# The pair sums of the expert search move from VectorE to GpSimd, tile by tile; two casts become reductions, and the shift follows the products

## The chip, the cores and the metric

The kernel runs on one core of one Trainium2 chip. The time is that of the device for one execution, in microseconds (us). A core has five engines: TensorE (PE, matrix products), VectorE (DVE), ScalarE (ACT), GpSimd (POOL) and SyncE (SP, which only issues transfers here).

## What is computed

The input is 2 sequences of 4096 rows of 256. A first part, which the change doesn't touch, is an attention-like layer with normalisation; it gives `x1`. The second part is a layer of experts that are looked up by product keys, for each of the 8192 rows:

```python
q = (x @ Wq + bq).reshape(B, S, 8, 64)               # x: normalised x1
q1, q2 = q[..., :32], q[..., 32:]
s1, s2 = einsum('bshd,nd->bshn', q1, K1), einsum('bshd,nd->bshn', q2, K2)   # 64 scores each
v1, i1 = top_k(s1, 10);  v2, i2 = top_k(s2, 10)
all_scores  = v1[..., :, None] + v2[..., None, :]    # 10 x 10 sums of pairs
all_indices = i1[..., :, None] * 64 + i2[..., None, :]
vals, best = top_k(all_scores, 10)
expert_idx = take_along_axis(all_indices, best)
scores = softmax(vals)
h = gelu(x . W_down[expert_idx]) * scores
out = sum over heads and the 10 experts of h * W_up[expert_idx]
x = x + layernorm(out)
```

## The kernel before

The first phase (attention) takes the first fifth of the span or so. The second, `experts_phase`, works on 32 chunks of 256 rows, each as two tiles (t = 0, 1) of 128 rows, one row per partition. It gathers no experts. It computes the products of all rows with all 4096 reachable experts on TensorE, applies Gelu, multiplies by a dense matrix of gates that is zero where an expert isn't chosen, and multiplies by `W_up`. The matrix of gates is itself made by TensorE from one-hot matrices of the chosen indices.

All five engines run programs of their own, written out by hand, that wait on semaphores. Each is a loop over rounds `m` from -3 to 32, software-pipelined: in round `m` TensorE does the expert products of chunk `m`, VectorE searches for chunk `m + 2` and makes the one-hots of chunk `m + 1`. The order within a round is fixed in the code.

**VectorE** in a round, in order: moments of chunk m+3 (`moments_in`, L1508), `decode` of m+1, for each tile the two sorts of lists (`lists_first`, `lists_rest`, L1481 to L1500: 16 lists of 64 scores, the best 16 with places, in `val` and `idx`), `pair_sums` (L1519, into `cand`), for each tile `pairs_top` (L1530 to L1546: the best 10 of 27 candidate sums of each of 8 heads, in `top` with places in `pos`), `shift` (L1576: the best minus their maximum, for the softmax), `mask` (L1552 and L1560: the places are cast to f16, and compared with the 27 numbers of candidates), `product` (L1569: the comparison's result times the candidates' expert numbers `cid`), `onehots_r` for blocks 0 and 1 (L1412, L1417, L1419), `onehots_q` for 2 (L1398), the moments of the output (`finish`), `onehots_q` for 3, `onehots_r` for 2, `norm_out`, `onehots_r` for 3, `soften`.

**GpSimd** in a round: `root` (L1004, L1007: the root of a variance), then 16 steps p. A step has `mix` (L1023: Gelu's result times gates, in place in `hid`), in some steps another item, and in steps 0 to 12 a part of the one-hots (`onehots`, L1038). The other items are `add_input` at step 0, `low_x` at 1, `norm_in` at 2, `low_gates` at `AT_GLO` = 5 (L1046), and `numbers` and `pair_numbers` at `AT_CID` = 10 (L1054, L1055, L1064, L1067: the expert numbers of the 27 candidates).

**TensorE** in a round: for 16 steps `down` (L1198: 12 products of 256 columns) and, three steps later, `up` (L1209: 8 products, which need `mix` of that step). `hid` has four buffers and the bank of `down` two. At step 16 come the transposes of chunk m+3, then the last three `up`, the queries of m+3 (L1173), `sum_picks` (L1146, needs `product`), `scores` (L1183), `turn_picks`, and four blocks of `gate_matrix` (L1123). Each needs its blocks of one-hots: block 2 the third `onehots_r`, block 3 the fourth.

**ScalarE** applies Gelu to each `down` (L1349, `gelu`) and copies the gates (L1244). Transfers are all issued by SyncE.

`PAIRS` lists the 27 of 100 pairs that can be among the best ten, as five blocks (first a, number of a, number of b, place): `[(0, 1, 10, 0), (1, 1, 5, 10), (2, 1, 3, 15), (3, 2, 2, 18), (5, 5, 1, 22)]`. For 8 heads of one tile these are 80, 40, 24, 32 and 40 sums per partition; the kernel before adds for both tiles (16 heads) at once, 160, 80, 48, 64 and 80.

## Time and profile before

| | |
|---|---|
| median of 3 runs | 3562.35 us (3560.73 to 3564.18) |
| the profiled execution | 3565.71 us, its span 3563.9 us |
| busy share | TensorE 89%, VectorE 87%, ScalarE 59%, GpSimd 54% |
| mean granted TensorE clock | 0.891 of full speed |
| HBM traffic | 94 GB/s over the span |

The span is from the first to the last instruction. Times in rows of a timeline are us from the span's start. A busy share is an average over stages that are limited by different things, so the rows below are of one round of the second phase, from 2037 to 2120 us; the round before and after look the same. Line numbers (L1023) are those of the kernel before.

### The profile page before, as it was taken

What the parts mean: (1) busy time and instruction counts of PE and PEld (TensorE: products, weight loads), DVE (VectorE), ACT (ScalarE), POOL (GpSimd) and SP (SyncE); (2) the same over time, 40 slices, a digit from 0 to 9 for tenths busy, and PEclk for the clock granted to TensorE, in tenths of its full rate; (3) what the DMA queues carried; (4) which work ended last, traced back from release to release, by engine and by line L of the source; (5) the groups of instructions that cost most, each with busy time, mean ns of one, the idle gap of its engine ahead of it and who ended that gap; (6) DMA issues with size and microseconds to landing.
All of it is one profiled execution on the core that took longest, in us unless ns stands there. A gap on an engine that the chain in (4) does not pass through costs nothing. (4 is left out here: it accounts for less than half of the span.)

```text
span 3563.9 us, 91251 instructions
## 1 busy us (share of the span) xinstructions
PE 3177.3 (89%) x31284; PEld 2733.0 (77%) x31284; DVE 3086.5 (87%) x15020; ACT 2120.2 (59%) x4411; POOL 1935.4 (54%) x1758
## 2 busy tenths in 40 slices
PE   5999999972599999999999999999999999999988
PEld 3666666642488888888888888888888888888878
DVE  5666666656999999999999999999999999999971
ACT  3444444422666666666666766666666666766662
POOL 1333333333466666556556666666556656666664
PEclk9999999986699988988888999889998888999988
DMA  2111111103333333333333333333333333333332
GB/s 64 48 54 54 54 54 54 42 30 133 141 117 117 116 105 114 122 105 105 105 105 118 125 119 119 117 108 105 124 112 105 105 105 115 124 124 117 114 117 95
DMA packets 132328, 356.85 MB, mean 100 GB/s; under 512 B 13865, under 2 KB 61609, under 8 KB 129452
## 3 DMA queue, kind: packets, MB, share of 16 engines
q1 hardware_dynamic: 131868, 351.03, 30.3%
q8 instruction: 251, 4.11, 0.5%
q14 instruction: 209, 1.71, 0.2%
HBM read 309.01 MB, written 25.17 MB: 94 GB/s over the span
## 5 line engine op out<-in xcount | busy, mean ns | idle before, releaser
L1209 PE MATMUL b_ps_a<-b_wup,b_hid 128*128 128x256 f32 x4096 | 955.8, 379 | 1.5 <-POOL b_hid L1023 1.5
L1198 PE MATMUL b_ps_h<-b_xT_hi,b_wd_split 128*128 128x256 f32 x4096 | 931.9, 311 | 22.7 <-ACT b_hid L1349 22.5
L1209 PEld LDWEIGHTS b_ps_a<-b_wup,b_hid 128*128 128x128 f32 x4096 | 744.3, 190 | 85.7 <-POOL b_hid L1023 1.7
L1023 POOL TENSOR_TENSOR b_hid<-b_hid,b_gates 128x512 f32<-128x512 f32 x512 | 661.9, 1295 | 197.8 <-ACT b_hid L1349 197.8
L1198 PEld LDWEIGHTS b_ps_h<-b_xT_hi,b_wd_split 128*128 128x128 f32 x4096 | 703.5, 200 | 38.3 <-issue 27.9
L1328 ACT ACTIVATE b_ohq<-b_q_no,b_minus_qid 80x128 f16<-80x128 f16 x2048 | 648.7, 391 | 1.0
L1004 POOL TENSOR_SCALAR b_rstd<-b_mv 128x2 f32<-128x2 f32 x64 | 136.4, 2131 | 860.8 <-DVE b_mv L1388 860.8
L1123 PE MATMUL b_ps_s<-b_ohr,b_ohq 80*128 80x32 f16 x16384 | 452.6, 185 | 167.1 <-issue 125.5
L1198 PE MATMUL b_ps_h<-b_xT_lo,b_wd_split 128*128 128x256 f32 x2048 | 596.9, 291 | 0.0
L1123 PEld LDWEIGHTS b_ps_s<-b_ohr,b_ohq 80*128 80x128 f16 x16384 | 443.8, 102 | 176.0 <-issue 132.3
L1349 ACT ACTIVATE b_hid<-b_ps_h 128x512 f32<-128x512 f32 x512 | 303.8, 593 | 371.5 <-PE b_ps_h L1198 371.3
L1038 POOL TENSOR_TENSOR b_ohq<-b_qT 80x640 f16<-80x640 f16 (+1 forms) x416 | 519.8, 1250 | 0.0
L1244 ACT ACTIVATE b_gates<-b_ps_s 128x512 f32<-128x512 f32 x512 | 298.1, 595 | 245.8 <-PE b_ps_s L1123 243.9
L1198 PEld LDWEIGHTS b_ps_h<-b_xT_lo,b_wd_split 128*128 128x128 f32 x2048 | 412.0, 201 | 9.9
L1336 ACT ACTIVATE b_ohq<-b_ohq,b_one 80x1024 f16<-80x1024 f16 x256 | 291.6, 1139 | 0.1
L1398 DVE TENSOR_TENSOR b_ohq<-b_qid,b_q_no 80x8192 f16<-80x8192 f16 x64 | 284.0, 4438 | 0.2 <-issue 0.2
L240 POOL TENSOR_TENSOR a_ret<-a_prod 128x512 f32<-128x512 f32 x64 | 84.9, 1327 | 329.7 <-DVE a_prod L618 329.7
L1519 DVE TENSOR_TENSOR b_cand<-b_val 128x80 f32<-128x80 f32 (+3 forms) x160 | 219.6, 1435 | 2.9
L1485 DVE FIND_INDEX8 b_idx<-b_val,b_score 128x8 uint16<-128x64 f32 x1024 | 200.4, 218 | 0.0
L1500 DVE FIND_INDEX8 b_idx<-b_val,b_score 128x8 uint16<-128x64 f32 x1024 | 200.4, 219 | 0.0
L1492 DVE MATCH_REPLACE8 b_score<-b_val,b_score 128x64 f32<-128x64 f32 x1024 | 199.8, 209 | 0.0
L480 ACT COPY a_carry<-a_ps_c 32x512 f32<-32x512 f32 x128 | 68.0, 576 | 216.9 <-PE a_ps_c L336 216.7
(192 smaller groups left out, 5508.8 us busy)
## 6 DMA issues: line engine op xcount, KB each, us to landing
b_wd_split<-wd_parts SPq DMA_DIRECT2D x512, 512.0 KB, 3.8
a_keysh<-a_key SPq DMA_DIRECT2D x16, 896.0 KB, 5.4
a_x<-in_x SPq DMA_DIRECT2D x16, 512.0 KB, 4.9
x_between<-a_y SPq DMA_DIRECT2D x16, 512.0 KB, 3.2
b_x<-x_between SPq DMA_DIRECT2D x32, 256.0 KB, 2.7
wd_parts<-b_wd_split SPq DMA_DIRECT2D x16, 512.0 KB, 2.9
b_x1t<-x_between SPq DMA_DIRECT2D x32, 256.0 KB, 5.5
out<-b_y SPq DMA_DIRECT2D x32, 256.0 KB, 5.6
```

The lines of the kernel that those rows point to most:

```text
L1023: G.tensor_tensor(hid[:, p % 4, :, :], hid[:, p % 4, :, :], gates[:, 2 * p:2 * p + 2, :], ALU.mult).then_inc(mix_done, 1)
L1038: G.tensor_tensor(ohq[:, tok, :].rearrange("p n (a b) -> p n a b", a=16), oh16[:, tok, :].unsqueeze(3).to_broadcast(shape), oh8[:, tok, :] ...
L1123: mm = T.matmul(bank[:, n * NR:(n + 1) * NR], ohq[:, tok, :], ohr[:, b % 2, tok - b * BLK, part, :], start=part == 0, stop=part == 1)
L1198: mm = T.matmul(hbank[p % 2][:, j * C:(j + 1) * C], a, c, start=i == 0, stop=i == len(parts) - 1)
L1209: mm = T.matmul(abank[:, t * D:(t + 1) * D], hid[:, p % 4, j, t * P:(t + 1) * P], wup[:, 2 * p + j, :], start=p == 0 and j == 0 and t == 0 ...
L1244: S.mul(gates[:, :, g * GROUP:(g + 1) * GROUP], sbank[fills["gates", m, g] % 3][:, :].rearrange("p (n r) -> p r n", r=NR), 1.0 / GATE_SCAL ...
L1328: op = S.activation(ohq[:, BLK + i, :], q_no[0:SLOTS, :], ACT.Abs, bias=minus_qid[:, i:i + 1])
L1336: S.activation(rows, rows, ACT.Relu, bias=one[:, :], scale=-1.0).then_inc(ohq_act_done, 1)
L1349: S.activation(hid[:, p % 4, :, :], hbank[p % 2][:, :].rearrange("p (j c) -> p j c", j=2), ACT.Gelu).then_inc(gelu_done, 1)
L1398: V.tensor_tensor(ohq[:, tok, :].rearrange("p n (q s) -> p n q s", s=2), qid[:, tok, :].unsqueeze(2).to_broadcast(shape), q_no[0:SLOTS, :] ...
L1485: op = V.max_index(idx[:, t, l, 0:8], val[:, t, l, 0:8], src(l))
L1519: op = V.tensor_tensor(cand[:, :, off:off + na * nb].rearrange("p h (a b) -> p h a b", a=na), v[:, :, 0, a0:a0 + na].unsqueeze(3).to_broad ...
```

## The change

The pair sums leave VectorE. A new `pair_sums(m, t)` on GpSimd makes them for one tile at a time, so in ten instructions and not five, after `mix` of steps 7 (tile 0) and 10 (tile 1). There is no wait between its five instructions; ahead of them it waits for the tile's lists and for the last use of `cand`. `pairs_top` of a tile waits for the sums of that tile alone (`cand_done` becomes one semaphore per tile). `numbers` and `pair_numbers` go from step 10 to 12, and `low_gates` from 5 to 4. On VectorE, `mask` casts the places of the chosen pairs (u16 to f16) by a maximum over a last axis of one element in place of a copy, and `shift` comes after `product`, no longer ahead of `mask`.

```diff
@@ -34,7 +34,8 @@
 AT_GATES = 1
 POOL_PARTS = 13
 WIDE = 3
-AT_GLO, AT_CID = 5, 10
+AT_GLO, AT_CID = 4, 12
+AT_SUMS = (7, 10)
 ACT_PARTS = 8
 NQ_ACT = NQ
 
@@ -879,7 +880,8 @@
     wd_out = [sem(f"b_wd_out{i}") for i in range(WD_SLOTS)]
 
     half_set, xT_lo_done, wd_lo_done, mix_done, res_done = (sem(f"b_{n}") for n in ("half", "xT_lo", "wd_lo", "mix", "res"))
-    ohq_pool_done, cid_done, glo_done = (sem(f"b_{n}") for n in ("ohq_pool", "cid", "glo"))
+    ohq_pool_done, cid_done, glo_done, ids_done = (sem(f"b_{n}") for n in ("ohq_pool", "cid", "glo", "ids"))
+    cand_done = [sem(f"b_cand{i}") for i in range(NT)]
     eps_done = [sem(f"b_eps{i}") for i in range(2)]
     rstd_done = [sem(f"b_rstd{i}") for i in range(2)]
 
@@ -888,7 +890,7 @@
     norm_done = [sem(f"b_norm{i}") for i in range(2)]
     lists_done = [sem(f"b_lists{i}") for i in range(NT)]
     pairs_done = [sem(f"b_pairs{i}") for i in range(NT)]
-    ids_done, cand_done, posf_done, mask_done, picks_done = (sem(f"b_{n}") for n in ("ids", "cand", "posf", "mask", "picks"))
+    posf_done, mask_done, picks_done = (sem(f"b_{n}") for n in ("posf", "mask", "picks"))
     shift_done, gsum_done, grecip_done, gate_done = (sem(f"b_{n}") for n in ("shift", "gsum", "grecip", "gate"))
     q_no_done, eid_done, fields_done, qid_done, id16_done, oh16_done = (
         sem(f"b_{n}") for n in ("q_no", "eid", "fields", "qid", "id16", "oh16"))
@@ -1045,6 +1047,17 @@
                 pool.wait_ge(ohr_lo_done, BLOCKS * m)
             G.tensor_tensor(glo[:, :, :], twice(gateT[:, :]), ghi[:, :, :], ALU.subtract).then_inc(glo_done, 1)
 
+        def pair_sums(m, t):
+            v = val[:, t, :, :].rearrange("p (h s) k -> p h s k", s=2)
+            pool.wait_ge(lists_done[t], 5 * (m + 1))
+            if m:
+                pool.wait_ge(pairs_done[t], 5 * m)
+            for a0, na, nb, off in PAIRS:
+                op = G.tensor_tensor(cand[:, t * HEADS:(t + 1) * HEADS, off:off + na * nb].rearrange("p h (a b) -> p h a b", a=na),
+                                     v[:, :, 0, a0:a0 + na].unsqueeze(3).to_broadcast([P, HEADS, na, nb]),
+                                     v[:, :, 1, 0:nb].unsqueeze(2).to_broadcast([P, HEADS, na, nb]), ALU.add)
+            op.then_inc(cand_done[t], 1)
+
         def numbers(m):
             i = idx[:, :, :, 0:TOPK].rearrange("p t (h s) k -> p h s k t", s=2)
             pool.wait_ge(lists_done[0], 5 * (m + 1))
@@ -1085,6 +1098,9 @@
                     norm_in(m + 3)
                 if p == AT_GLO and has(m + 1):
                     low_gates(m + 1)
+                for t in range(NT):
+                    if p == AT_SUMS[t] and has(m + 2):
+                        pair_sums(m + 2, t)
                 if p == AT_CID and has(m + 2):
                     numbers(m + 2)
                     pair_numbers(m + 2)
@@ -1473,7 +1489,7 @@
             src = lambda l: score[:, t, l, :]
             dve.wait_ge(score_done, 4 * m + 3 + t)
             if m:
-                dve.wait_ge(cand_done, m)
+                dve.wait_ge(cand_done[t], m)
                 dve.wait_ge(shift_done, m)
                 dve.wait_ge(posf_done, m)
                 dve.wait_ge(ids_done, m)
@@ -1509,23 +1525,11 @@
             op.then_inc(stats_done[0], 1)
             aggregate(0, m)
 
-        def pair_sums(m):
-            v = val[:, :, :, :].rearrange("p t (h s) k -> p (t h) s k", s=2)
-            dve.wait_ge(lists_done[0], 5 * (m + 1))
-            dve.wait_ge(lists_done[1], 5 * (m + 1))
-            if m:
-                dve.wait_ge(pairs_done[1], 5 * m)
-            for a0, na, nb, off in PAIRS:
-                op = V.tensor_tensor(cand[:, :, off:off + na * nb].rearrange("p h (a b) -> p h a b", a=na),
-                                     v[:, :, 0, a0:a0 + na].unsqueeze(3).to_broadcast([P, NT * HEADS, na, nb]),
-                                     v[:, :, 1, 0:nb].unsqueeze(2).to_broadcast([P, NT * HEADS, na, nb]), ALU.add)
-            op.then_inc(cand_done, 1)
-
         def pairs_top(m, t):
             src = lambda h: cand[:, t * HEADS + h, :]
             vals = lambda h: top[:, t * HEADS + h, :]
             ids = lambda h: pos[:, t * HEADS + h, :]
-            dve.wait_ge(cand_done, m + 1)
+            dve.wait_ge(cand_done[t], m + 1)
             for h in range(HEADS):
                 op = V.max(vals(h)[:, 0:8], src(h))
             op.then_inc(pairs_done[t], 1)
@@ -1549,8 +1553,9 @@
         def mask(m):
             dve.wait_ge(pairs_done[NT - 1], 5 * (m + 1))
             for t in range(NT):
-                op = V.tensor_copy(posf[:, :, t].rearrange("p (h k) -> p h k", h=HEADS),
-                                   pos[:, t * HEADS:(t + 1) * HEADS, 0:TOPK])
+
+                op = V.tensor_reduce(posf[:, :, t].rearrange("p (h k) -> p h k", h=HEADS),
+                                     pos[:, t * HEADS:(t + 1) * HEADS, 0:TOPK].unsqueeze(3), AX.X, ALU.max)
             op.then_inc(posf_done, 1)
             dve.wait_ge(posf_done, m + 1)
             if m:
@@ -1599,13 +1604,11 @@
                 lists_rest(m + 2, 0)
                 lists_first(m + 2, 1)
                 lists_rest(m + 2, 1)
-                pair_sums(m + 2)
                 pairs_top(m + 2, 0)
                 pairs_top(m + 2, 1)
+                mask(m + 2)
+                product(m + 2)
                 shift(m + 2)
-                mask(m + 2)
-            if has(m + 2):
-                product(m + 2)
             if has(m + 1):
                 onehots_r(m + 1, 0)
             if has(m + 1):
```

## Rows read from the trace of the kernel before

**Rows 1.** The page, part 1: busy time, share of the span and instructions of each engine

```profile
PE 3177.3 (89%) x31284; PEld 2733.0 (77%) x31284; DVE 3086.5 (87%) x15020; ACT 2120.2 (59%) x4411; POOL 1935.4 (54%) x1758
```

**Rows 2.** Windows: stretch, length, busy of PE, PEld, DVE, ACT, POOL, clock, DMA

```profile
2037.70:2082.70 45.00, 43.92 (x285) 40.97 (x284) 44.29 (x375) 35.95 (x90) 44.36 (x42) 1.00 0.48 153
2082.70:2113.60 30.90, 25.87 (x476) 22.91 (x475) 30.45 (x28) 16.75 (x28) 5.85 (x2) 0.80 0.23 78
```

**Rows 3.** Timeline of GpSimd: start, length, engine, line, operation, tiles, idle before

```profile
2037.69 1.31 POOL L1023 TENSOR_TENSOR b_hid<-b_hid,b_gates 128x512 f32<-128x512 f32 x1 [3.91 <-ACT b_hid L1349]
...
2063.39 1.29 POOL L1023 TENSOR_TENSOR b_hid<-b_hid,b_gates 128x512 f32<-128x512 f32 x1
...
2068.31 1.27 POOL L1023 TENSOR_TENSOR b_hid<-b_hid,b_gates 128x512 f32<-128x512 f32 x1
2069.67 0.46 POOL L1054 TENSOR_SCALAR b_id<-b_idx 128x160 f16<-128x160 uint16 x1
...
2070.93 1.40 POOL L1064 TENSOR_TENSOR b_cid<-b_id 128x160 f16<-128x160 f16 x5
...
2072.59 1.26 POOL L1038 TENSOR_TENSOR b_ohq<-b_qT 80x640 f16<-80x640 f16 x1
...
2078.51 2.53 POOL L1023 TENSOR_TENSOR b_hid<-b_hid,b_gates 128x512 f32<-128x512 f32 x2
2081.36 1.27 POOL L1023 TENSOR_TENSOR b_hid<-b_hid,b_gates 128x512 f32<-128x512 f32 x1 [0.32 <-ACT b_hid L1349]
```

**Rows 4.** Timeline of VectorE in the same round

```profile
2063.57 7.06 DVE L1519 TENSOR_TENSOR b_cand<-b_val 128x160 f32<-128x160 f32 x5
...
2082.17 0.63 DVE L1576 TENSOR_TENSOR b_gate<-b_val 128x160 f32<-128x160 f32 x1
...
2083.08 2.41 DVE L1560 TENSOR_TENSOR b_score<-b_posf,b_pair_no 128x4320 f16<-128x4320 f16 x1
...
2087.84 1.22 DVE L1412 TENSOR_TENSOR b_ohr<-b_rid,b_q_no 80x2048 f16<-80x2048 f16 x1
...
2112.92 0.31 DVE L1582 TENSOR_REDUCE b_gsum<-b_gate 128x16 f32<-128x160 f32 x1
```

**Rows 5.** Timeline of VectorE in the second round, without `mix` on GpSimd

```profile
916.45 1.17 DVE L1519 TENSOR_TENSOR b_cand<-b_val 128x160 f32<-128x160 f32 x5
```

**Rows 6.** Groups by form and an instruction's lengths (ns, least/median/most), all rounds

```profile
L1519 DVE TENSOR_TENSOR b_cand<-b_val 128x160 f32<-128x160 f32 x32 | 191.3, 5980 | 2.9
...
L1576 DVE TENSOR_TENSOR b_gate<-b_val x32: 324/612/949, 866.8 to 3397.2; 128x160 f32<-128x160 f32 x32
```

**Rows 7.** Timeline of both engines in the round of chunk 29

```profile
3397.18 0.32 DVE L1576 TENSOR_TENSOR b_gate<-b_val 128x160 f32<-128x160 f32 x1
...
3397.77 2.41 DVE L1560 TENSOR_TENSOR b_score<-b_posf,b_pair_no 128x4320 f16<-128x4320 f16 x1
3398.75 2.56 POOL L1023 TENSOR_TENSOR b_hid<-b_hid,b_gates 128x512 f32<-128x512 f32 x1 [1.88 <-ACT b_hid L1349]
...
3400.21 3.36 DVE L1569 TENSOR_TENSOR b_score<-b_score,b_cid 128x4320 f16<-128x4320 f16 x1
```

**Rows 8.** Timeline of both engines at the output's variance

```profile
2100.42 4.39 DVE L1398 TENSOR_TENSOR b_ohq<-b_qid,b_q_no 80x8192 f16<-80x8192 f16 x1
...
2100.59 4.29 POOL L1004 TENSOR_SCALAR b_rstd<-b_mv 128x2 f32<-128x2 f32 x1 [17.97 <-DVE b_mv L1388]
```

**Rows 9.** Groups of GpSimd by form: count, busy us, mean ns, idle before

```profile
L1064 POOL TENSOR_TENSOR b_cid<-b_id 128x32 f16<-128x32 f16 x64 | 14.7, 251 | 0.0
L1064 POOL TENSOR_TENSOR b_cid<-b_id 128x160 f16<-128x160 f16 x32 | 14.7, 459 | 2.7
```

**Rows 10.** Timeline of TensorE behind the last `down`

```profile
2082.65 5.34 PE L1209 MATMUL b_ps_a<-b_wup,b_hid 128*128 128x256 f32 x24
...
2108.56 3.57 PE L1123 MATMUL b_ps_s<-b_ohr,b_ohq 80*128 80x32 f16 x128 [2.73 <-issue]
2113.10 3.57 PE L1123 MATMUL b_ps_s<-b_ohr,b_ohq 80*128 80x32 f16 x128 [0.97 <-issue]
```

## The prediction

> **What bounds the kernel now.** I read the page first. VectorE and TensorE are both near nine tenths busy and GpSimd at 54% [rows 1], which names no bound. So I took one chunk of the second phase (32 chunks of about 82 us), and split it with the window table at the points where GpSimd starts and stops [rows 2]. In the first stretch, 45 us, GpSimd is busy 44.36, TensorE 43.92 at a granted clock of 1.00, and VectorE 44.29. In the second, 31 us, VectorE alone is full (30.45 of 30.90). The 6 us that are left of the period are TensorE's last gate block (3.57, [rows 10]) and its first down product. The chain of work is thus: GpSimd (level with TensorE) in the first stretch, VectorE in the second, then TensorE's last gate block and the first down product, which let GpSimd start again.
>
> The timeline of GpSimd [rows 3] shows the first stretch as one string of instructions without holes, from 2037.69 to 2082.63, except 0.32 ahead of the last `mix`, which waits for its Gelu. The instruction after `mix(10)` is `numbers`, the first with a hole (0.09) before it.
>
> VectorE in the same stretch [rows 4]: lists end at 2063.5, and the five pair sums take 7.06. They need 1.17 when GpSimd is not in a string [rows 5]. They end at 2070.63, 1.05 after `mix(10)`; the mean of the first of the five is 5980 ns over the 32 chunks [rows 6]. So nearly 6 us of each chunk's pair sums is VectorE waiting for GpSimd. That wait does not set the end, though: VectorE comes to `shift` at 2082.17, and that takes 0.63 where 0.32 is its own length in chunk 29 [rows 7]. It ends at 2082.80, just after GpSimd's last `mix`. The median over 32 chunks is 612 ns [rows 6], so this is the rule. Even without the pair sums VectorE would only wait longer there.
>
> Two more places show that the two engines shut each other out for f16 work also. In chunk 29 `mix` takes 2.56 while the 2.41 us compare of `mask` runs, and `product` behind it takes 3.36 in place of 2.41 [rows 7]. GpSimd's small `root` takes 4.29 under a 4.39 us compare [rows 8]. The sum of both engines' work on the shared path sets the period.
>
> The Trainium skill ("SBUF — State Buffer", section "SBUF: two separate sides") says that VectorE instructions with two SBUF inputs and GpSimd instructions exclude each other for a whole instruction, whichever starts first. The trace agrees on the exclusion. If it also meant a hand-over after each instruction, the first pair sum would have waited at most the 1.3 us of one `mix`; it waited through five instructions, from the `mix` at 2063.39 to the one at 2068.31 [rows 3].
>
> **The change, part by part.** I follow the chunk of [rows 3, 4].
>
> *GpSimd gains the pair sums.* Ten instructions on 432 elements per partition (80, 40, 24, 32, 40, twice). The nearest rows are the six of `pair_numbers`, which add on exactly 432 elements too: from 2070.93 to 2072.59, 1.66 us [rows 3]. Their 160 and 32 element forms are 459 and 251 ns [rows 9], 1.63 ns per element, which leaves (1.66 − 0.70)/6 = 0.16 fixed. For f32, `mix` goes every 1.24 us with 512 elements when back to back, (1.24 − 0.16)/512 = 2.1 ns. So S = 10 × 0.16 + 432 × 2.1 ns = 2.50 us. From below, fixed costs alone, 1.6. From above, every instruction alone: the 0.25 of the 32 element form [rows 9] and some 0.02 more for its size and type, and a hole of 0.09 before each as before `numbers`: 10 × 0.36 = 3.6, about 3.7. I take 2.50, since `pair_numbers` is the same kind of instruction in a row without holes.
>
> *Where it lies.* In a string without holes all of it moves GpSimd's end, less the 0.32 of Gelu wait that it fills: + 2.18, from 2082.63 to 2084.81. It costs TensorE little: `up(13)` starts behind four transposes at 2082.65 and its `mix` ends at 2079.8 now, 2082.3 then; `up(15)` starts about 2086.2 (last third of the 24 products, [rows 10]) and needs 2084.8. `numbers` goes from behind `mix(10)` to behind `mix(12)`; it is the same 3.0 us, ends at about 2080, and `product` comes later. `low_gates`, one place earlier, is read by the one-hots behind `product` only; nothing. No DMA moves and SP's queue waits for none of these.
>
> *VectorE loses the pair sums* (1.2 of work, 5.9 of waiting). `pairs_top(0)` can start at 2063.6, as tile 0's sums stand behind `mix(7)`, which ends 1.2 (one `onehots`) ahead of the `mix` at 2063.39, and end at 2062.2 + 1.25. It takes 5.7 (half of 2070.63 to 2082.17). `pairs_top(1)` must wait: the sums of tile 1 stand behind `mix(10)` and end at 2069.6 + 2.5 = 2072.1. It ends at 2077.9: 4.2 ahead of now. Behind it stand `mask`, `product`, `shift`, and the next chunk's one-hots.
>
> *The casts as maxima.* The two casts fill the 0.28 from `shift`'s end to the compare's start; a reduction of 160 to 16 elements takes 0.31 [rows 4], so 0.2 to 0.3 each. They read one input and end at about 2078.4, under GpSimd's string, where they cost nothing, nor would they at double. Without that cover the end would move by their 0.5.
>
> *The compare of `mask` takes over the wait.* It is ready at 2078.4. The last hole, ahead of `pair_numbers`, lies 1.35 behind the end of the `mix` ahead of `numbers` [rows 3]. That is `mix(12)` then; it ends at 2077.5 now (the `mix` at 2078.51, less one short `onehots`), at 2077.5 − 3.0 for `numbers` + 2.5 = 2077.0 then. So the hole is at 2078.4 too. If the compare misses it, it waits 6 us, to GpSimd's end at 2084.8. If it catches it, the rest of GpSimd's string and its end move by the same 2.41, and only `product` is left behind it: the same sum, as the two engines' work adds up either way. TensorE's `up(13)` would then be 2.1 late, still under its 2.73 below. I need not choose.
>
> *From GpSimd's end to the first `onehots_r`* (L1412). Now 2087.84 − 2082.63 = 5.21. Then: the compare begins 0.15 ahead of the recorded end (`shift` ended 2082.80 with 0.32 of its own), compare and product take 4.76 to the next start [rows 4], and `shift` 0.32 less the 0.08 by which neighbours overlap: −0.15 + 4.76 + 0.24 = 4.85. Saved: 0.36.
>
> *Sum per chunk*: 2.50 − 0.32 − 0.36 = + 1.82. What follows L1412 is full on VectorE up to `onehots_r(3)`, for which TensorE waits already (2.73 and 0.97, [rows 10]; the transposes and `up`s ahead of it have that to spare), so it goes on whole.
>
> 29 chunks (0 to 28) go like this one: + 53. In chunk 29 GpSimd waits for Gelu more [rows 7]; I put + 1. The two first rounds have no `mix`; there VectorE saves the 1.17 of [rows 5] each: − 2.3. That is + 51.5. The profiled execution took 3565.7 (span 3563.9), 3.4 above the median of the runs. So 3565.7 + 51.5 − 3.4 = **3614 us**, 1.4% slower.
>
> **The rivals.**
> *A. The work slides under (faster).* The compare and product of `mask` run beside the `mix`es, because f16 compares need nothing that GpSimd holds. For it: no trace row has a VectorE f16 instruction ready during the long string. Then L1412 starts about 2083.5, 4.3 earlier, and TensorE's last two blocks could come up to 2.73 + 0.97 = 3.7 earlier, and the chunk with them: − 110, 3452 us. It decides when `product` ends ahead of GpSimd's last `mix`. Against it: [rows 7, 8]. Chance 0.07.
> *B. Nothing to measure.* The pair sums cost under 0.9 us on GpSimd (then 0.9 − 0.68 = 0.2 per chunk, + 6 us in all), or TensorE's pace hides them. The fixed costs alone are 1.6, and the hole that they can fill is 0.32. Time 3562 to 3569, chance 0.05.
> *C. The sums cost twice (slower by more).* Small f32 sums with broadcast operands may be slower than `mix` and `pair_numbers` tell. With S = 5 the period grows by 4.3: + 125 in all, 3686. Against it: `pair_numbers` has broadcast operands too. Chance 0.06.
> *D. A hand-over after each instruction (slower by more).* Compare and product (4.8) and `shift` lie inside the string and push the last `mix`es, and the one-hots behind them alternate with these, 1.2 at a time. `mix(15)` then ends at about 2092.6, `up(15)` near 2094.3 and not 2088.0: 6.3 later, less 2.73 of slack, 3.6 per chunk, + 104 in all, 3665. For it: in chunk 29 a waiting `mix` came in between compare and product [rows 7]. Against it: five instructions of GpSimd's string let nobody in [rows 3, 4]. Chance 0.04. The Trainium skill's sentence named above, read as such a hand-over, would make this the expected case.
> *Forecast*: chance 0.78.
>
> **How the numbers follow.** S = 1.6 gives 0.92 per chunk, + 25 (3588); S = 3.7 gives 3.02, + 86 (3648). An S of fixed costs alone is unlikely, so the low end is S = 2.0 (3599) and 4 us below; the high end is S = 3.7 and a step towards C and D: 3595 to 3655. That leaves out A to D (0.22) but a part of C and D. Differences under 0.2% (7 us) can't be told from none: faster 0.07, same 0.05, slower 0.88.
>
> **What would show it.** In the changed trace: the compare of `mask`, or `product` behind it, at 8 to 9 us in place of 2.41, ending behind GpSimd's last `mix`; no VectorE wait ahead of its list work, but some 2.8 idle ahead of `pairs_top(1)`; GpSimd's stretch from first to last `mix` at 47.1 in place of 44.94 with no Gelu wait in it; TensorE's wait ahead of the third gate block at about 4.5. The prediction is wrong if compare and product both run inside the string without moving it (A), if the ten sums don't take 1.6 to 3.7, or if the string breaks up (D).

## The result and the profile after

The changed kernel takes 3597.75 us (median of 4 runs, 3597.01 to 3600.05). The kernel before takes 3561.54 on the same chip (3560.12 to 3564.18). The ratio is 1.0102, with a 95% interval of 1.0084 to 1.0119: 1% slower. The forecast was 3614 with 3595 to 3655 around it, so the direction and the range held, and the size was too large by two fifths: + 36 measured, + 51.5 forecast. The profiled execution took 3600.05, its span 3598.3.

The busy times on the page, for [rows 1]:

```profile
PE 3189.2 (89%) x31284; PEld 2737.5 (76%) x31284; DVE 3001.3 (83%) x14860; ACT 2120.7 (59%) x4411; POOL 2068.6 (57%) x2078
```

VectorE has 85 us less: 32 × 1.17 = 37 of it is work. The rest is the balance of waiting that is booked as busy, less at the pair sums and more at `product`. GpSimd has 133 us more, 32 × 2.27 = 73 of it the sums, the rest mostly waiting. TensorE has 12 more for the same 31284 products.

The lengths of one instruction (ns, least/median/most, first and last start, forms): `mix`, then `product`, the compare of `mask`, and the reductions that stand where the casts stood.

```profile
L1025 POOL TENSOR_TENSOR b_hid<-b_hid,b_gates x512: 1252/1284/5441, 962.1 to 3584.9; 128x512 f32<-128x512 f32 x171
...
L1574 DVE TENSOR_TENSOR b_score<-b_score,b_cid x32: 2407/6835/6846, 867.4 to 3430.5; 128x4320 f16<-128x4320 f16 x32
L1565 DVE TENSOR_TENSOR b_score<-b_posf,b_pair_no x32: 2407/2623/2632, 865.0 to 3426.6; 128x4320 f16<-128x4320 f16 x32
L1557 DVE TENSOR_REDUCE b_posf<-b_picked x64: 233/242/250, 864.5 to 3426.4; 128x80 f16<-128x80 uint16 x64
```

The first row is the best ruler for a round. Its first and last start lie 2622.8 apart; for the kernel before they are 2585.5 apart (965.0 to 3550.5). That is + 37.3 over the rounds with experts, 1.29 for each of the 29 that the forecast counted. (Up to the first `mix` of chunk 29, at 3355.08 before and 3388.61 now, it is 36.4, 1.26 each; the other 0.9 lies behind it, where the forecast had put + 1.) I use this distance, "the loop", for every kernel below, since the profiled execution may start some microseconds earlier or later (the first `mix` came between 953.9 and 966.9 in the thirteen kernels). In the second row, `product` has a median of 6.84 us where its own work is 2.41: the wait has landed there. The forecast named compare or `product` as the place.

One round, GpSimd's timeline (start, length, engine, line, operation, tiles), for [rows 3]:

```profile
2073.63 1.20 POOL L1056 TENSOR_TENSOR b_cand<-b_val 128x80 f32<-128x80 f32 x5
2074.76 1.28 POOL L1040 TENSOR_TENSOR b_ohq<-b_qT 80x640 f16<-80x640 f16 x1
...
2082.15 1.21 POOL L1056 TENSOR_TENSOR b_cand<-b_val 128x80 f32<-128x80 f32 x5
2083.29 1.29 POOL L1040 TENSOR_TENSOR b_ohq<-b_qT 80x640 f16<-80x640 f16 x1
...
2088.39 0.34 POOL L1067 TENSOR_SCALAR b_id<-b_idx 128x160 f16<-128x160 uint16 x1
2088.80 0.66 POOL L1068 TENSOR_SCALAR b_id<-b_idx 128x160 f16<-128x160 uint16 x1
2089.54 3.56 POOL L1077 TENSOR_TENSOR b_cid<-b_id 128x160 f16<-128x160 f16 x5
2093.07 0.33 POOL L1080 TENSOR_TENSOR b_cid<-b_id 128x80 f16<-128x80 f16 x1
2093.36 1.04 POOL L1040 TENSOR_TENSOR b_ohq<-b_qT 80x512 f16<-80x512 f16 x1
2094.36 3.70 POOL L1025 TENSOR_TENSOR b_hid<-b_hid,b_gates 128x512 f32<-128x512 f32 x3
```

and VectorE's in the same round, for [rows 4]:

```profile
2083.40 0.63 DVE L1534 MAX8 b_val<-b_cand 128x8 f32<-128x27 f32 x6 [2.76 <-POOL b_cand L1056]
...
2089.21 0.39 DVE L1557 TENSOR_REDUCE b_posf<-b_picked 128x80 f16<-128x80 uint16 x2
2089.64 2.62 DVE L1565 TENSOR_TENSOR b_score<-b_posf,b_pair_no 128x4320 f16<-128x4320 f16 x1
2093.50 6.83 DVE L1574 TENSOR_TENSOR b_score<-b_score,b_cid 128x4320 f16<-128x4320 f16 x1 [1.24 <-POOL b_cid L1080]
2100.26 0.31 DVE L1581 TENSOR_TENSOR b_gate<-b_val 128x160 f32<-128x160 f32 x1
2100.49 1.21 DVE L1428 TENSOR_TENSOR b_ohr<-b_rid,b_q_no 80x2048 f16<-80x2048 f16 x1
```

Five things are to be seen.

1. The ten sums take 1.13 and 1.14 us from start to next start (2073.63 to 2074.76, 2082.15 to 2083.29): S = 2.27.
2. `pairs_top(1)` waits 2.76 for its sums. VectorE waits again behind it, at `product`, so nothing shows that this one costs time.
3. The compare is ready at 2089.64, 0.10 after `pair_numbers` began, so the recorded hole ahead of `pair_numbers` has passed. It still gets in, 0.21 later (2.62 for its own 2.41), ahead of the second of the six short instructions, where no hole is recorded. The first five go from 1.40 [rows 3] to 3.56. So the compare caught GpSimd's string, and the string moved.
4. `product` waits 1.24 for `cid`. It then stands behind `onehots` and three `mix`es, and ends at 2100.33. GpSimd's end is 2098.06.
5. The first `onehots_r` begins 2.43 after GpSimd's end, where it was 5.21, since only `product` is left there.

The sum for this round: GpSimd's stretch, from its first `mix` at 2049.15 to its end, is 48.91 in place of 44.94, + 3.97; the tail up to the first `onehots_r` is 2.78 shorter; together + 1.19. Rounds differ by some tenths, and the mean is the 1.29 above.

TensorE's timeline, for [rows 10]: the last three `up`, and the third block of gates.

```profile
2095.67 5.45 PE L1225 MATMUL b_ps_a<-b_wup,b_hid 128*128 128x256 f32 x24 [1.40 <-POOL b_hid L1025]
...
2121.20 3.58 PE L1139 MATMUL b_ps_s<-b_ohr,b_ohq 80*128 80x32 f16 x128 [2.27 <-issue]
```

TensorE now waits 1.40 for `mix(13)`, which is new, and 2.27 ahead of the third block in place of 2.73. The windows (length, then busy of PE, PEld, DVE, ACT, POOL, clock, DMA share, GB/s), for [rows 2]:

```profile
2049.15:2098.10 48.95, 47.20 (x298) 43.76 (x298) 44.17 (x371) 37.16 (x92) 48.67 (x52) 0.99 0.51 160
2098.10:2125.60 27.50, 23.08 (x445) 20.34 (x444) 27.19 (x23) 15.55 (x26) 5.85 (x2) 0.80 0.14 55
```

GpSimd fills the first stretch (48.67 of 48.95) and VectorE the second (27.19 of 27.50), as before. The first has grown and the second has shrunk by less.

### The profile page after: what moved, and what is told of

Its sections match the earlier page's. It is cut to its first block, busy times and chain, and to the rows that moved or that the text cites. A ratio compares the mean times of both kernels' runs of the same rounds, so it can differ in the third digit from the quotient of the medians.

```text
span 3598.3 us, 91441 instructions
## 1 busy us (share of the span) xinstructions
PE 3189.2 (89%) x31284; PEld 2737.5 (76%) x31284; DVE 3001.3 (83%) x14860; ACT 2120.7 (59%) x4411; POOL 2068.6 (57%) x2078
## 4 chain that ended last, share of the span: by engine, by line
POOL 31%; PE 23%; issue 17%; DVE 4%; ACT 4%; POOLq 0%; DVEq 0%; ACTq 0%
POOL b_hid L1025 11%; POOL b_ohq L1040 10%; PE b_ps_s L1139 10%; PE b_ps_a L1225 5%; PE b_ps_s L1199 3%; PE b_ps_s L1189 3%; POOL b_cid L1077 3%; PE b_ps_m L1162 2%; POOL b_cand L1056 2%; POOL b_x L1030 2%; POOL b_y L1014 1%; ACT L1322 1%; POOL b_glo L1048 1%; ACT b_gates L1260 1%; ACT L1319 1%
## 5 line engine op out<-in xcount | busy, mean ns | idle before, releaser
L1225 PE MATMUL b_ps_a<-b_wup,b_hid 128*128 128x256 f32 x4096 | 958.7, 379 | 42.2 <-POOL b_hid L1025 42.2
L1574 DVE TENSOR_TENSOR b_score<-b_score,b_cid 128x4320 f16<-128x4320 f16 x32 | 209.6, 6548 | 37.6 <-POOL b_cid L1080 37.5
L1303 ACT ACTIVATE b_qT<-b_ps_s,b_bq 128x256 f32<-128x256 f32 x128 | 53.7, 471 | 252.0 <-PE b_ps_s L1189 252.0
```

The lines of the kernel that those rows point to most:

```text
L1225: mm = T.matmul(abank[:, t * D:(t + 1) * D], hid[:, p % 4, j, t * P:(t + 1) * P], wup[:, 2 * p + j, :], start=p == 0 and j == 0 and t == 0 ...
L1574: V.tensor_tensor(w4, w4, cid[:, :, :, :].rearrange("p h c t -> p h (c t)").unsqueeze(2).to_broadcast([P, HEADS, TOPK, NPAIR * NT]), ALU.m ...
```

## The experiments

All are timed against the kernel before on the same chip. Diffs are against the changed kernel unless said otherwise. The loops are those of one profiled execution each, and the executions of one kernel lie up to 11 us apart (experiment 2), so a difference of a few us between two loops is not told from none by itself.

**1. Only the sums move.** Casts, and the place of `shift`, as in the kernel before; the new steps of `numbers` and `low_gates` stay.

```
-                op = V.tensor_reduce(posf[...], pos[...].unsqueeze(3), AX.X, ALU.max)
+                op = V.tensor_copy(posf[...], pos[...])
...
+                shift(m + 2)
                 mask(m + 2)
                 product(m + 2)
-                shift(m + 2)
```

> The move of the sums to GpSimd alone, with its new places in the steps: the casts are copies and shift comes ahead of mask, as in the kernel before. If the work of both engines on the shared path sets the period, this is the whole loss: shift catches the last hole ahead of pair_numbers, the compare then finds the string closed and waits to GpSimd's end, and a round is 0.2 to 0.5 us longer than in the changed kernel (3603 to 3612 us). If the casts as copies can't run beside GpSimd's string, they end behind its last mix, at the upper end of this. Rival (the reductions and the new order are what costs, the sums are free): a time near the kernel before, 3562.

3585.75, ratio 1.0077 (1.0061 to 1.0094); its loop is 2614.6. The move of the sums alone is thus most of the loss. What was expected of the rest had the wrong sign: without it the kernel is not slower but a little faster (0.25% by the ratios, whose intervals overlap, and 8.2 us by the loops). The compare did not find the string closed behind `shift`. Both engines' timeline:

```profile
2080.19 0.66 POOL L1068 TENSOR_SCALAR b_id<-b_idx 128x160 f16<-128x160 uint16 x1
...
2080.61 0.33 DVE L1581 TENSOR_TENSOR b_gate<-b_val 128x160 f32<-128x160 f32 x1
2080.85 0.60 DVE L1557 CAST b_posf<-b_picked 128x80 f16<-128x80 uint16 x2
...
2081.49 2.45 DVE L1565 TENSOR_TENSOR b_score<-b_posf,b_pair_no 128x4320 f16<-128x4320 f16 x1
...
2084.89 6.84 DVE L1574 TENSOR_TENSOR b_score<-b_score,b_cid 128x4320 f16<-128x4320 f16 x1 [0.95 <-POOL b_cid L1080]
```

`shift` gets in at the end of `numbers` at its own length, 0.33. In the changed kernel it stands behind `product`, on the path.

**2. All but the sums.** The kernel before, with the reductions and the order `mask`, `product`, `shift`.

```
-                op = V.tensor_copy(posf[...], pos[...])
+                op = V.tensor_reduce(posf[...], pos[...].unsqueeze(3), AX.X, ALU.max)
...
-                shift(m + 2)
                 mask(m + 2)
-            if has(m + 2):
                 product(m + 2)
+                shift(m + 2)
```

> The kernel before with the casts as reductions and shift behind product; the sums stay on VectorE. Mask is ready about when GpSimd's last mix ends (2082.6 in the round of the prediction), the first onehots_r starts 0.2 us earlier: 29 x 0.2 = 6 us faster than before, 3556. Rival (a reduction is dear, or the order costs): slower than before by 10 us or more.

3550.46, 0.9975 (0.9965 to 0.9984); loop 2578.6, 0.24 us a round less than before. In the kernel before, the casts stand behind `shift`, and so behind GpSimd's end; here nothing that waits stands ahead of the reductions, and the 0.28 us that the casts took between `shift` and the compare is gone. So on its own this part of the change brings 9 us (6 to 12), and the move of the sums, on top of it, costs more than the 36 us that the changed kernel loses.

**3. The hole missed?** `numbers` one step earlier, so that the compare comes after `pair_numbers`.

```
-AT_GLO, AT_CID = 4, 12
+AT_GLO, AT_CID = 4, 11
```

> The changed kernel with numbers and pair_numbers at step 11 and not 12, so that the last hole in GpSimd's string passes some 2 us before the compare of mask is ready. The compare then waits to GpSimd's end (a compare of 8 to 9 us), the last mixes are 2.2 us earlier and TensorE's ups are no longer late. Both branches gave the same sum in the prediction: 0.26 us per round longer than the changed kernel, + 8 us, 3605. Rival (the late ups are what costs in the changed kernel, not the shared path): some 1 us per round shorter, 3570 or less.

3596.2, 1.0108 (1.0091 to 1.0124); loop 2620.9, for 2622.8 in the changed kernel. Both engines:

```profile
2084.79 7.30 DVE L1565 TENSOR_TENSOR b_score<-b_posf,b_pair_no 128x4320 f16<-128x4320 f16 x1
2085.10 1.27 POOL L1025 TENSOR_TENSOR b_hid<-b_hid,b_gates 128x512 f32<-128x512 f32 x1
2086.33 1.04 POOL L1040 TENSOR_TENSOR b_ohq<-b_qT 80x512 f16<-80x512 f16 x1
2087.33 5.88 POOL L1025 TENSOR_TENSOR b_hid<-b_hid,b_gates 128x512 f32<-128x512 f32 x3
2092.13 3.35 DVE L1574 TENSOR_TENSOR b_score<-b_score,b_cid 128x4320 f16<-128x4320 f16 x1
```

The compare missed `pair_numbers`. Its own 2.41 end with the 7.30, so it began its work at 2089.7: five instructions had ended by then, counted with the `onehots` that ran when it came. It got in between two of the last three `mix`es, which take 5.88 where three take 3.70 in the changed kernel. GpSimd's stretch has the compare in it as before, and the time is the same. The prediction's two branches (the compare caught in the string, or behind it) were said to have one sum. This is a third place, it has that sum too, and no hole is recorded where it got in. The branch in which the compare waits to the string's end was not met in any run with thirteen parts and the sums on GpSimd, so the equal sum of the two branches is shown only for these two places.

**4. `numbers` earlier, in the kernel before.** This moves the only place with holes to where VectorE arrives with its pair sums, and so tests whether the 6 us wait of [rows 6] cost anything.

```
-AT_GLO, AT_CID = 5, 10
+AT_GLO, AT_CID = 5, 8
```

> The kernel before with numbers and pair_numbers at step 8 and not 10: the same work, but the hole in GpSimd's string comes 5 us earlier, about 1 us after VectorE is ready for its pair sums. Their first instruction should fall from 6.0 to about 1.3 us. If that wait was off the path, the saved 5 us come back as a longer shift ahead of GpSimd's last mixes, and the time is 0 to 18 us less than before (3544 to 3562). Rival (the wait of the pair sums is what bounds VectorE): near 4 us per round less, 3450.

3542.46, 0.9952 (0.9935 to 0.9968). The groups of the first pair sum, of the casts and of `shift` (count, busy, mean ns, idle before):

```profile
L1519 DVE TENSOR_TENSOR b_cand<-b_val 128x160 f32<-128x160 f32 x32 | 47.0, 1469 | 2.9
...
L1552 DVE CAST b_posf<-b_picked 128x80 f16<-128x80 uint16 x64 | 42.3, 706 | 0.0
...
L1576 DVE TENSOR_TENSOR b_gate<-b_val 128x160 f32<-128x160 f32 x32 | 82.9, 2590 | 1.1
```

and one round of both engines:

```profile
1659.57 3.97 DVE L1576 TENSOR_TENSOR b_gate<-b_val 128x160 f32<-128x160 f32 x1
1659.84 1.03 POOL L1038 TENSOR_TENSOR b_ohq<-b_qT 80x512 f16<-80x512 f16 x1
1660.84 2.51 POOL L1023 TENSOR_TENSOR b_hid<-b_hid,b_gates 128x512 f32<-128x512 f32 x2
1663.46 0.31 DVE L1552 CAST b_posf<-b_picked 128x80 f16<-128x80 uint16 x2
1663.64 1.27 POOL L1023 TENSOR_TENSOR b_hid<-b_hid,b_gates 128x512 f32<-128x512 f32 x1 [0.29 <-ACT b_hid L1349]
1663.81 3.37 DVE L1560 TENSOR_TENSOR b_score<-b_posf,b_pair_no 128x4320 f16<-128x4320 f16 x1
```

The first pair sum fell from 5980 to 1469 ns, 4.5 us a round, and the loop fell by 20.2 (2565.3), 0.7 us a round. The wait was cover, as the prediction held: taken away in one place, most of it came back in others. In 19 of the 30 rounds with `mix` it came back as in the one shown: `shift` waits to the pause ahead of GpSimd's last `mix` (3.84 to 3.98), and the compare behind it waits for that `mix`. In 10 rounds `shift` gets in after the instruction that is running (0.34 to 0.49), and the casts wait in its place:

```profile
2068.71 3.53 DVE L1552 CAST b_posf<-b_picked 128x80 f16<-128x80 uint16 x2
```

By the means of all 32 rounds, against the kernel before, `shift` is 1.98 longer (2.59), the two casts 1.01, the compare 0.54 and `product` 0.33. Together that is 3.9 of the 4.5, which leaves the 0.7 that the loop gained. The time lies 1.5 us under the range that was expected. The second kind of round shows that a cast waits for GpSimd.

**5. The sums of tile 0 made twice** (the first time into memory that is free then).

```
-            for a0, na, nb, off in PAIRS:
-                op = G.tensor_tensor(cand[...])
+            for to in ([] if t else [twin]) + [cand[...]]:
+                for a0, na, nb, off in PAIRS:
+                    op = G.tensor_tensor(to[...])
```

> The changed kernel, with the five sums of tile 0 done twice on GpSimd: once more into memory that is free at the time, as f16, and then as they are. That is 1.13 us more per round on GpSimd, as these five take in the changed kernel's trace. VectorE has room: tile 1's sums, for which it waits, move by the same. If GpSimd's sums lie on the path in full, a round is 1.1 us longer: + 32 us on the changed kernel, 3630, ratio to the kernel before 1.019. Rival (the loss of the changed kernel is in the waits around the sums, TensorE's late ups above all, and these give way): under + 10 us.

3631.09, 1.0197 (1.018 to 1.0214). The added five instructions take 1.14 us from start to next start in this trace too (2086.00 to 2087.14 in one round). The loop is 2651.6, 28.8 more than that of the changed kernel, 0.99 a round for 1.14 of added work.

**6. One block of sums of five.** The kernel leaves out the other four, so it picks other experts; the number and kind of all other instructions in a round stay.

```
+        G.memset(cand[:, :, :], 0.0)
...
-            for a0, na, nb, off in PAIRS:
+            for a0, na, nb, off in PAIRS[0:1]:
```

> The changed kernel, with one of the five sums of a tile alone on GpSimd (the 80 elements of the first row of pairs); the other 19 candidates keep what they had, so that the choice of experts is another. GpSimd has 2 x 0.84 = 1.7 us less per round, all else is as in the changed kernel. If its work is on the path in full: 49 us less than the changed kernel, 3549, ratio 0.9965, so that freeing VectorE of its 1.2 us and of the 6 us of waiting is worth next to nothing even when GpSimd pays only 0.6. Rival (VectorE's wait of the kernel before was worth several us per round and the sums' price ate it): 3500 or less.

3540.2, 0.9939 (0.9923 to 0.9956). The one sum left of a tile, and the instruction behind it:

```profile
2042.89 0.34 POOL L1057 TENSOR_TENSOR b_cand<-b_val 128x80 f32<-128x80 f32 x1
2043.18 1.27 POOL L1041 TENSOR_TENSOR b_ohq<-b_qT 80x640 f16<-80x640 f16 x1
```

From start to next start it takes 0.29, so two are 0.59 us a round, 1.7 of the 2.27 are gone, and the loop is 52.6 shorter, 1.81 a round. Experiments 5 and 6 stand on both sides of the changed kernel and change nothing else on the path but the length of the sums. The string sets the time nearly microsecond for microsecond (0.9 and 1.1 per us). The time is 9 us under the 3549 expected: with VectorE free of its pair sums and GpSimd paying 0.6 for them, the kernel is 0.6% faster than before.

**7. Room on GpSimd.** Experiment 2, with 7 of 13 parts of the one-hots on GpSimd. VectorE makes the other 29 rows of block 0 behind `shift`, in one more compare.

```
-POOL_PARTS = 13
+POOL_PARTS = 7
+POOL_TOK = 35
...
-            tok = slice(b * BLK, (b + 1) * BLK)
+            tok = slice(b * BLK if b else POOL_TOK, (b + 1) * BLK)
...
                 shift(m + 2)
+            if has(m + 1):
+                onehots_q(m + 1, 0)
```

> e2_rest_only with less of the one-hots of block 0 on GpSimd: 35 of 64 rows in 7 parts of 1.22 us in place of 13, and VectorE makes the other 29 by one compare (about 2.0 us, ahead of the first onehots_r). If the sum of both engines' work sets the period, it falls by 7.1 - 2.0 us of such work as far as TensorE's pace allows: GpSimd waits for Gelus from about step 10, VectorE gets compare and product in these holes, and the first onehots_r starts 2 us earlier: 60 us less than e2_rest_only, 3490. Rival (VectorE only comes in behind GpSimd's last mix whatever lies before it): + 2.0 per round, 3608.

3523.1, 0.989 (0.9873 to 0.9906). Both engines, and the window of a whole round:

```profile
2056.30 2.41 DVE L1562 TENSOR_TENSOR b_score<-b_posf,b_pair_no 128x4320 f16<-128x4320 f16 x1
2057.08 2.78 POOL L1024 TENSOR_TENSOR b_hid<-b_hid,b_gates 128x512 f32<-128x512 f32 x1 [1.88 <-ACT b_hid L1351]
2058.74 3.38 DVE L1571 TENSOR_TENSOR b_score<-b_score,b_cid 128x4320 f16<-128x4320 f16 x1
...
2063.36 2.08 DVE L1400 TENSOR_TENSOR b_ohq<-b_qid,b_q_no 80x3712 f16<-80x3712 f16 x1
```

```profile
2016.56:2097.60 81.04, 76.29 (x884) 70.34 (x884) 79.75 (x434) 55.73 (x124) 47.41 (x40) 0.89 0.36 115
```

Once the string has holes (GpSimd waits 1.88 for Gelu), compare and `product` go in between the `mix`es, and VectorE's next one-hots start 0.1 us behind GpSimd's end (2063.25). 2.1 us of new VectorE work a round are paid for and 1.2 a round are left over (2578.6 to 2544.5). VectorE is busy 79.75 of 81.04 and GpSimd 47.41. VectorE's share was as high in the kernel before (80.80 of 82.06, a window of the round of [rows 3]), but there some 6 us of it were the wait of the pair sums; here the first pair sum has a mean of 1374 ns, `product` of 3315 and `shift` of 1327, which is some 3 us of waiting in all. So VectorE is nearer to being the bound by its own work; that it is the bound was not tested. The gain is about half of the 60 us expected.

**8. Nine parts** (29 rows become 19, otherwise as 7).

> As e7_parts7, with 9 parts (45 rows) on GpSimd and 19 rows by VectorE (1.3 us). The holes come later, but VectorE has 0.7 us less behind them: 2.7 us less per round than e2_rest_only if compare and product still find holes, 3472; if they come too late for them, near e2_rest_only + 0.5 per round, 3565.

3592.12, 1.0083 (1.0067 to 1.01): slower than with thirteen parts and than with seven, and far from both times expected. Both engines:

```profile
2077.71 5.78 DVE L1521 TENSOR_TENSOR b_cand<-b_val 128x160 f32<-128x160 f32 x5
2079.91 2.52 POOL L1024 TENSOR_TENSOR b_hid<-b_hid,b_gates 128x512 f32<-128x512 f32 x2
2082.52 0.46 POOL L1055 TENSOR_SCALAR b_id<-b_idx 128x160 f16<-128x160 uint16 x1
```

VectorE's five pair sums wait until `numbers` here (5.78 for 1.17 of work, where seven parts have 1.90). It then reaches the compare at 2095.44, when GpSimd's last `mix` (2095.37) is already running. From the sums to the compare VectorE has next to no idle time, so nothing covers the wait of the sums, and it costs: 4.6 for the five sums beyond their work, 3.9 more than in 7, and the loop is 2.4 us a round longer than there. This is read from the trace; no run moves the place of `numbers` with nine parts. GpSimd has four parts of 1.22 less than before and VectorE one compare of 1.34 more (start to next start), so the work of the two together is 3.5 less a round, and the loop is longer (2614.1 for 2585.5). The rule that the sum of both engines' work sets the period holds only while the wait is covered.

**9 and 10. The change, with room.** 9 is the changed kernel with the edit of 7. 10 has the sums and `numbers` earlier as well:

```
-AT_GLO, AT_CID = 4, 12
-AT_SUMS = (7, 10)
+AT_GLO, AT_CID = 4, 10
+AT_SUMS = (6, 9)
```

> The changed kernel with 7 parts of one-hots on GpSimd and the 29 other rows by VectorE, as in e7_parts7; it differs from e7_parts7 by the move of the sums (and its steps). GpSimd idles 6.1 us per round in e7_parts7 while its mixes wait for Gelus, so the 2.3 us of sums should find room, and VectorE comes to the compare up to 2 us earlier; mixes 13 to 15 and the compare, product and one-hots then still take turns. 0 to 1.4 us less per round than e7_parts7: 3483 to 3523. Rival (GpSimd's sums are paid in full whatever room it has): + 2.3 per round, 3590.

> As e9_after_parts7, with the sums at steps 6 and 9, numbers and pair_numbers at 10 and not 12, so that GpSimd has only mixes, with Gelu waits between them, when VectorE comes to the compare (about 37.6 us from the first mix). The compare then starts up to 2 us earlier than in e9_after_parts7: 0.5 to 1.5 us less per round, 3470 to 3510. If the turns with the last three mixes set the pace, the same as e9_after_parts7.

9: 3512.45, 0.9855 (0.9839 to 0.9872). 10: 3494.42, 0.9815 (0.9799 to 0.9831), the fastest here, 67 us under the kernel before. Both lie in the ranges expected. Against 7, moving the sums, with the new steps that go with it, gains 0.3 us a round (2544.5 to 2536.4; the intervals of 7 and 9 just part), where it cost 1.5 on top of 2 (2578.6 to 2622.8). In 10, GpSimd's busy time in a whole round is 46.45 of 80.34, so the sums have room there:

```profile
2000.16:2080.50 80.34, 77.06 (x892) 71.16 (x892) 78.92 (x430) 55.97 (x124) 46.45 (x51) 0.91 0.35 116
```

**11. `shift` first, with the reductions.** Tells which part of 1 it was.

```
+                shift(m + 2)
                 mask(m + 2)
                 product(m + 2)
-                shift(m + 2)
```

> The changed kernel with shift ahead of mask again, the reductions kept; between the changed kernel and e1_sums_only. In e1_sums_only shift took 0.33 us in the hole ahead of pair_numbers, and the first onehots_r came 0.2 us earlier than in the changed kernel. If that is the difference of these two, this runs as e1_sums_only: 3586, ratio 1.007. If the reductions cost it, it runs as the changed kernel: 3598, ratio 1.010.

3590.64, 1.0081 (1.0064 to 1.0098); loop 2614.3, which is that of 1 (2614.6). Both engines' timeline, VectorE's part:

```profile
2083.62 0.33 DVE L1581 TENSOR_TENSOR b_gate<-b_val 128x160 f32<-128x160 f32 x1
2083.86 0.38 DVE L1557 TENSOR_REDUCE b_posf<-b_picked 128x80 f16<-128x80 uint16 x2
2084.28 2.41 DVE L1565 TENSOR_TENSOR b_score<-b_posf,b_pair_no 128x4320 f16<-128x4320 f16 x1
```

So in the changed kernel the place of `shift` costs 8.5 us of loop, 0.29 a round: its 0.31 less the overlap. The ratio's interval overlaps that of the changed kernel, as that of 1 does, so neither ratio shows it alone. What carries it is that both kernels with `shift` first came out faster by nearly the same (0.21% and 0.25%, loops 8.5 and 8.2), and that both traces show `shift` off the path. Reductions and casts can't be told apart in the time.

## Why the prediction came out as it did

**What bounds the kernel: right.** A string without holes on GpSimd, then VectorE full. Experiments 5 and 6 moved the length of the string both ways, and the loop followed with + 0.99 for + 1.14 and − 1.81 for − 1.7. Experiment 4 took 4.5 us a round out of the wait of the pair sums and gained 0.7.

**S: right in kind, 0.23 too large.** 2.27 us measured for the 2.50 taken, inside 1.6 to 3.7. By the prediction's form (10 × 0.16, and the rest shared by 432 elements) that leaves 1.6 ns per element, which is what `pair_numbers` has in f16. Taking 2.1 from `mix` was the mis-sized part of this term.

**Where it lies: right.** The idle time in GpSimd's string fell by 0.32, from 0.56 to 0.24 us in the round shown, as the Gelu hole filled.

**`pairs_top(1)`: right.** 2.76 idle ahead of it for a forecast 2.8. The table of waits (us, count, longest) of the changed kernel has it for all rounds, 87.3/32 = 2.7 each:

```profile
DVE b_val L1534 <- POOL b_cand L1056: 87.3, 53, 2.8
```

**The compare: that it takes over the wait was right, and of the two branches left open it was the caught one.** The forecast gave one sum for both. It let the compare in by the last hole; in fact it came 0.10 behind that hole and got in between two short instructions of `pair_numbers`. In the caught branch the length of GpSimd's stretch should have been 47.1 + 2.4 = 49.5; it is 48.91. "47.1" stood in the prediction as what the trace would show, and so did a compare or `product` of 8 to 9 us; both fit the other branch only (`product` took 6.84). Two terms of this branch came out smaller. The compare lengthens the string by 2.17, not 2.41 (the second instruction of `pair_numbers` takes 2.50 for its usual 0.33). And 0.15 of the stretch is not placed. With S, 0.23 + 0.24 + 0.15 = 0.62, and 1.82 − 0.62 = 1.20 is the 1.19 of this round.

**The casts: nothing, as forecast** (experiments 11 and 1). **The place of `shift`: not costed, and it costs.** The prediction counted its 0.24 in the 4.85 behind GpSimd's end, as if it lay there in either order. Experiments 1 and 11 show that ahead of the compare it gets into the holes of `numbers` and costs nothing: some 8 us of the 36 are its. This is the part of the change that the prediction didn't weigh against its alternative; in the kernel before, where no hole is near, the other order did no harm (experiment 2).

**TensorE: the wait ahead of the third block was wrong.** 4.5 forecast, 2.27 measured. The forecast took the `up`s to be on time. In the caught branch `mix(13)` is late (the prediction had this, with 2.1, and as hidden), TensorE waits 1.40 for it, and all that follows moves with it; the slack shrinks instead of growing. It still hides the delay. The prediction's own 4.5 less its 2.1 would have been 2.4, close to the 2.27: the sign that it gave was again that of the other branch.

**First rounds: can't be told.** − 2.3 forecast. The first `mix` is 2.9 earlier (962.1 for 965.0). Over all kernels with the sums on GpSimd it is at 958.7 in the mean (eight kernels), with them on VectorE at 964.5 (five), but single kernels lie up to 5 us off these means.

**The sum.** Rounds 29 × 1.29 = + 37.3 and − 2.9 give + 34.4, and the profiled executions differ by 3600.05 − 3565.71 = 34.3. Put another way, a round is longer by S less what the rest of the change saves: 2.27 − 0.98 measured, 2.50 − 0.68 forecast. Both terms missed to the same side.

**The range held by little.** 3597.75 is 3 us above its low end. That end was drawn for S = 2.0 and 4 us more, with all other terms exact. With the S that was measured the prediction's own sum gives 3607, and the other 9 us lie for the most part in the compare's term and the unplaced 0.15, where the range had 4 us of room. That it held all the same is because S was not at its low end, which is luck.

**The rivals.** A (under the string): false; what VectorE has ready in the string waits until it is let in, and then pushes the string. B: false, S is 2.27. C: false. D (a hand-over after each instruction): false in the main, `product` waits through `onehots` and three `mix`es. But see experiment 3 and the last section: there are places without a recorded hole at which VectorE gets in.

The Trainium skill ("SBUF — State Buffer", section "SBUF: two separate sides") has the two engines exclude each other for a whole instruction, whichever starts first. The exclusion agrees with the rows here (3.56 for `pair_numbers`' 1.40). As a turn after each instruction it does not: `product`, 2.41 of work, took 6.83.

## What to carry to other kernels

Waiting that an engine does in the shadow of another is not time to be won: taking 4.5 of VectorE's 6 us away won 0.7 in experiment 4, while 2.3 us more on the engine that casts the shadow cost 1.3 to 1.5. Before work is moved to an engine, look for whether it has holes in the stretch that sets the end. With six one-hot parts taken off GpSimd first, the same move gained (experiments 9 and 10). In this kernel a small instruction with two inputs cost nothing where the other engine's string has its short instructions, as `shift` in experiments 1 and 11.

## What was not expected of the hardware

VectorE's plain cast from uint16 to f16 waits for GpSimd: 706 ns in the mean in experiment 4, with 3.53 for two in the row shown, against 200 to 206 in the kernel before. A maximum over one element that does the same cast never waited: 233 to 250 over all 64, most of them under GpSimd's string. Experiments 1 and 11 differ in this alone, with both in the same place, under `numbers` and `pair_numbers`: two casts take 0.60 and two maxima 0.38.

VectorE is let in where GpSimd's instructions are short (those of `numbers` and `pair_numbers`, 0.25 to 0.7 us), without waiting for a long hole. Between instructions of 1.2 us it mostly waits. Counted with the one that runs, it was let in after five in the kernel before and in experiment 3, and after four in the changed kernel, where the string ends. In experiment 4 `shift` was let in after four, where the string pauses, in 19 rounds, and after one in 10; in these a cast took at most 2.31, which is no more than two. In experiment 3 the place is a boundary between two `mix`es that looks like the others in the trace, and so is that of `shift` in the 10 rounds. What tells it from the rest, no run here shows.

Work taken off GpSimd does not act in proportion: nine parts (2614.1) were slower than thirteen (2578.6, experiment 2) and than seven (2544.5).
